# Cross-attention: where the queries' input is rounded and its remainder taken

## The diff under test

Blocks 1 and 2 leave slot 0 on both engines. In slot 4 ScalarE now rounds blocks 0 and 1 ahead of the first copy of a transpose, and block 2 behind the last one; GpSimd takes all three remainders behind the scaling of unit 4.

```diff
@@ GpSimd, slot(g, n)
-                if n == 0:
-                    if live(g + 1, G) and not (isinstance(g, int) and g == 0):
-                        x_low(g + 1, 1)
-                        x_low(g + 1, 2)
...
                 if n == 4 and live(g + 2, G):
-                    x_low(g + 2, 0)
+                    for k in range(CX):
+                        x_low(g + 2, k)
@@ ScalarE, slot(g, n), n == 0
                     copy_pT(g, n, 0)
                     copy_pT(g, n, 1)
-                    if live(g + 1, G) and not (isinstance(g, int) and g == 0):
-                        x_high(g + 1, 1)
-                        x_high(g + 1, 2)
@@ ScalarE, slot(g, n), n == 4
                         evacuate(g, ("v", 3))
+                    if live(g + 2, G):
+                        x_high(g + 2, 0)
+                        x_high(g + 2, 1)
                     copy_pT(g, n, 0)
...
                     copy_pT(g, n, 2)
                     copy_pT(g, n, 3)
                     if live(g + 2, G):
-                        x_high(g + 2, 0)
+                        x_high(g + 2, 2)
```

## The program it belongs to

```python
q = _heads(hidden_states @ to_q_w)
h_txt = _sdpa(q, _heads(ehs_txt @ to_k_w), _heads(ehs_txt @ to_v_w))          # 77 tokens
h_obj = _sdpa(q, _heads(ehs_obj @ to_k_object_w), _heads(ehs_obj @ to_v_object_w))   # 4
h_oth = _sdpa(q, _heads(ehs_oth @ to_k_others_w), _heads(ehs_oth @ to_v_others_w))   # 4
h_ip = _sdpa(q, _heads(ehs_ip @ to_k_ip_w), _heads(ehs_ip @ to_v_ip_w))       # 43
out = _merge(h_txt) + SCALE_OBJ * _merge(h_obj) + SCALE_OTH * _merge(h_oth) + SCALE_IP * _merge(h_ip)
out = out @ to_out_w + to_out_b
out = (out + residual) / RESCALE
```

## Where the time went without the edit

| what | value |
|---|---|
| time, median of 3 runs | 1521.86 us |
| the profiled execution: its time, its span | 1521.8 us, 1520.0 us |
| TensorE's granted clock, mean | 0.993 |
| busy: PE, DVE, ACT, POOL | 96%, 84%, 74%, 68% |
| x_hi, one block on ACT, median | 622 ns |
| x_lo, one block on POOL, mean | 1279 ns |
| probs_r, issue to landing, median | 2.9 us |
| TensorE's transposes in slot 1 (one group) start | 712.67 us |
| start of the x_lo block of slot 4, two groups in sequence | 700.41 and 745.41 us |

### One profiled run, no edit

One profiled execution on the slowest core, in us unless ns is written; L12 is line 12 of the kernel. 1 busy time (PEld: TensorE's weight loads), 2 busy tenths in 40 slices (PEclk: granted clock), 3 DMA queues, 4 the chain that ended last, 5 costly groups with the idle time before them and its releaser, 6 DMA issues.

```text
span 1520.0 us, 45030 instructions
## 1 busy us (share of the span) xinstructions
PE 1461.9 (96%) x15928; PEld 1297.3 (85%) x15928; DVE 1278.9 (84%) x1744; ACT 1126.9 (74%) x1926; POOL 1034.7 (68%) x1068
## 2 busy tenths in 40 slices
PE   7989999999999999999999999999999999999996
PEld 3578888988888898888898888889888889888885
DVE  2589888889888988888988988898988898898893
ACT  2267777877787787777787778777778778777874
POOL 1358767668776667776766876666777676687654
PEclk9999999999999999999999999999999999999998
DMA  8155445455545445545545544544554554554443
GB/s 287 65 185 203 174 183 187 184 193 194 192 158 215 182 166 204 195 174 192 185 177 201 194 184 165 206 181 177 194 199 170 202 185 164 206 202 175 178 169 132
DMA packets 111713, 280.47 MB, mean 185 GB/s; under 512 B 16513, under 2 KB 62018, under 8 KB 111682
## 3 DMA queue, kind: packets, MB, share of 16 engines
q1 hardware_dynamic: 111682, 280.05, 50.2%
HBM read 88.71 MB, written 23.51 MB: 74 GB/s over the span
## 4 chain that ended last, share of the span: by engine, by line
POOL 48%; issue 38%; PE 9%; DMA 2%; POOLq 1%; DVE 1%; ACT 1%; SPq 1%; ACTq 0%; DVEq 0%
POOL probs L424 26%; POOL oT L434 6%; POOL c L405 5%; POOL probs L427 4%; POOL x_lo L413 3%; PE ring_ps L873 2%; POOL k_T L457 1%; PE job_ps L1064 1%; POOL vT L470 1%; PE ring_ps L1031 1%; PE s_ps L999 1%; PE job_ps L922 1%; PE job_ps L933 1%; DMA vT<-in_cT_small 1%; DMA small_scratch<-pT 1%
## 5 line engine op out<-in xcount | busy, mean ns | idle before, releaser
L424 POOL TENSOR_TENSOR probs<-probs,rl 128x1232 f32<-128x1232 f32 x320 | 578.6, 1829 | 110.9 <-DVE rl L799 110.9
L614 ACT ACTIVATE pT<-ring_ps 128x512 f32<-128x512 f32 x640 | 380.3, 600 | 186.5 <-PE ring_ps L1031 178.8
L756 DVE TENSOR_REDUCE m_seg<-s_ps 128x16 f32<-128x1232 f32 x320 | 355.8, 1154 | 164.3 <-PE s_ps L999 162.6
L770 DVE TENSOR_TENSOR probs<-s_ps,m_seg 128x1232 f32<-128x1232 f32 x320 | 354.2, 1150 | 0.0
L788 DVE TENSOR_REDUCE l_seg<-probs 128x16 f32<-128x1232 f32 x320 | 353.1, 1148 | 0.0
L1031 PE MATMUL ring_ps<-ident_r,probs_r 128*128 128x128 f32 x2560 | 317.4, 250 | 12.9 <-DMA probs_r<-probs 7.7
L597 ACT ACTIVATE probs<-probs 128x2048 f32<-128x2048 f32 x160 | 306.4, 1915 | 1.1 <-DVE probs L774 1.0
L1031 PEld LDWEIGHTS ring_ps<-ident_r,probs_r 128*128 128x128 f32 x2560 | 283.6, 141 | 25.6 <-ACT pT L614 8.9
L922 PE MATMUL job_ps<-c,w 128*128 128x312 f32 x1860 | 304.0, 312 | 0.0
L922 PEld LDWEIGHTS job_ps<-c,w 128*128 128x128 f32 x1860 | 268.3, 188 | 11.9 <-issue 11.9
L413 POOL TENSOR_TENSOR x_lo<-x_raw,x_hi 128x512 fp32r<-128x512 f32 x93 | 117.7, 1279 | 234.7 <-ACT x_hi L591 234.7
(11 more groups left out here) (69 smaller groups left out, 1485.8 us busy)
## 6 DMA issues: line engine op xcount, KB each, us to landing
probs_r<-probs SPq DMA_DIRECT2D x320, 512.0 KB, 2.9
c_in<-in_cT SPq DMA_DIRECT2D x32, 960.0 KB, 4.7
x_raw<-in_xT SPq DMA_DIRECT2D x32, 768.0 KB, 4.5
x_res<-in_x SPq DMA_DIRECT2D x128, 160.0 KB, 3.0
out<-y_all SPq DMA_DIRECT2D x128, 160.0 KB, 3.0
small<-small_scratch SPq DMA_DIRECT2D x31, 80.0 KB, 4.3
small_scratch<-pT SPq DMA_DIRECT2D x1, 2400.0 KB, 10.2
small_k<-small_scratch SPq DMA_DIRECT2D x62, 4.0 KB, 3.6
```

Source lines behind the costliest of these rows:

```text
L424: pool.tensor_tensor(pr[:, :, a:e], pr[:, :, a:e], r[:, :, s:s + 1].broadcast_to((P, UH, e - a)), ALU.mult)
L614: act.activation(pT[:, h:h + QH, :], ring[:, :].rearrange("p (h s) -> p h s", h=QH), ACT.Copy)\
L756: dve.tensor_reduce(m_seg[:, :, k:k + 1], s_heads[:, :, a:e], axis=AX.X, op=ALU.max).then_inc(max_reduced, 1)
L770: dve.tensor_tensor(pr[:, :, a:e], s_heads[:, :, a:e], m_seg[:, :, k:k + 1].broadcast_to((P, UH, e - a)), ALU.subtract)
```

## A guess before measuring

The prediction took TensorE as the bound, with a wait in every group for the queries' last remainder. Removing 26.2 us less 1.5 us for later transfers gives 1521.9 - 24.7 = 1497.2; it predicted 1497 us, range 1493 to 1507.

## Measured

The edit saved 1.6% of the run time.

The kernel takes 1497.04 us after the change (median of 4 runs, 1495.34 to 1498.11), 1521.62 us before on the same chip. The ratio is 0.9835 with a 95% interval of 0.9818 to 0.9852, so it is 24.6 us faster. The profiled execution took 1498.11 us, its span is 1496.3 us and TensorE is busy 98% of it in place of 96%.

A forecast was written before the change was run, and what follows sets the result against it.

The forecast's parts named there:

- The limit: TensorE, each group: its only wait in every group is for the queries' last remainder, 26.2 us in 30 waits.
- The gap on ScalarE: ScalarE, slot 4: idle 1.57 us before TensorE's transposes release the copy; two roundings take 1.14 us of it.
- the rival in which the copies of slot 4 are delayed: ScalarE, slot 4: roundings do not fit, copies come 1.14 us later; about 1530 us, chance of slower 0.03.
- The order on GpSimd: GpSimd, slot 4: two remainders fit its idle time, third falls where the single one was; unit 0's scaling starts as before.
- The spare time of the next limit: Transpose of unit 0 on TensorE: its scaled half lands at about 711.2, transposes move to 711.8, leaving 0.6 us.
- late landings: Transfers of scaled unit 0 that land later: 1.5 us taken off the gain.
- the sum 26.2 - 1.5 = 24.7: Whole kernel: wait removed, 26.2 us, less 1.5 us for later transfers, gives a gain of 24.7 us.

## Review

### Why the prediction was right

**The limit was named rightly, and it is the main cause.** The prediction said that TensorE sets the time and that its only wait in every group is for the last remainder of the queries' input, which GpSimd computes behind the scaling of unit 0: 26.2 us in all. After the change this wait is absent from the trace, a group takes 44.04 us in place of 45.00, and the kernel takes 1497.04 us in place of 1521.62. With the roundings left in their new place and two of the three remainders put back behind the scaling on GpSimd, the wait came back at exactly 26.2 us and the time at 1522.29 us. With one put back there was no wait, and the time was 1496.96 us. The gain is one deadline that is now met.

**The gap on ScalarE held two roundings.** The prediction put two roundings, 1.14 us of work, into 1.57 us of idle time in slot 4. The trace after shows 1.14 us of work and 0.53 us still idle, so the rival in which the copies of slot 4 are delayed did not occur.

**The order on GpSimd.** The prediction had the first two remainders run in GpSimd's idle time of slot 4, the third where the single one had been, and the scaling of unit 0 unmoved. All three are so: the first two start at 726.36, 0.7 us behind the scaling of unit 4 and as soon as ScalarE has rounded the first, the third at 733.29, and the scaling of unit 0 starts 3.3 us before TensorE's values' products, before and after (704.20 to 707.47, 693.01 to 696.29). The remainders are ready 8.1 us before the projection (689.25 + 1.29 = 690.54 to 698.61), where some 9 were forecast. The scaling of unit 0 in the kernel before:

```profile
704.20 3.60 POOL L424 TENSOR_TENSOR probs<-probs,rl 128x1232 f32<-128x1232 f32 x2
```

**The spare time of the next limit held for most groups.** A scaled unit goes by DMA to where TensorE transposes it. The prediction gave this transfer about 0.6 us to spare and took 1.5 us off for late landings. In a middle group it had about 0.5 (697.16 + 2.9 to 700.56), and in 27 groups in the middle TensorE never waits for it. In one group ahead of them and two behind them it does, for 1.64, 1.07 and 0.73 us, 3.4 us in sum, of which 0.2 was there before, more than the 1.5 allowed. In one of them the first half of the transfer took 4.6 us from issue to landing in place of 2.9. Why it is slower there was not tried and stays open. Against that, the wait was worth 0.96 us per group and not the recorded 0.87, as the pieces around it overlap again once it is gone; over the 27 groups that is 2.4 us more. So the sum 26.2 - 1.5 = 24.7 met the measured 24.6 with two of its terms off in opposite directions; that it did so to 0.1 us is luck, as the runs after the change lie 2.8 us apart.

**What the prediction did not see.** It worked out the two halves of the change together and did not ask whether both are needed. They are not: with the roundings moved and GpSimd's remainders left as before, two of them in slot 0 behind the scaling, the kernel took 1492.83 us. With the first block rounded early, GpSimd no longer stands idle until the end of slot 4 before it takes up slot 0, so its scaling of unit 0 starts 10.0 us before the values' products of TensorE in place of 3.3, and the remainders behind it come as much sooner. Taking the block that is rounded last in that place, as the change does, keeps the old wait of GpSimd and with it the small margin of the scaled unit. In the middle this variant takes as long per group as the change, 44.05 us against 44.04, but it has none of the three late waits: TensorE's waits for the scaled units are 7.4 us in 3, against 10.7 in 6. Whether it is faster than the change by more than the runs scatter is not settled, since the intervals overlap (0.9798 to 0.9837, against 0.9818 to 0.9852).

### What to carry to other kernels

When the busiest engine has one small wait per round, find the deadline behind it and ask by how much it is missed: here 0.87 us, so one block of 1.25 us moved ahead is enough (1496.96 us) and a second brings nothing (1497.04). Before moving work ahead of something on an in-order engine, look at who waits for that something: the same two blocks cost 85 us (1607.07) when they went ahead of the scaling, whose transfer then landed too late in every group. And look at what an engine waits for at the front of its program, not only at the busy work behind it: which block comes first decided here between 1493 and 1522 us with the same work in the same slots.

### What was not expected of the hardware

With two remainders put ahead of the scaling of unit 0 in the kernel before, TensorE waited about 2.16 us once per group, and behind one such wait its granted clock was 0.55 over a stretch of 3.8 us, where it had been 1.00 ahead of it: mostly the lower of the two levels, 1.2 and 2.4 GHz. In each of the 30 groups with this wait the four transposes behind it took 0.68 to 0.75 us in place of 0.46; in the group shown, nine matmuls took 2.34 in place of 1.58, and the slower stretch cost 1.43 us beyond the wait itself. With waits of 0.86 us in every group of the kernel before, the granted clock stayed at 1.00 in the stretches around them. A wait nearly as long, 2.08 us, up to 83.63 near the start of the changed kernel, left it at 1.00 over the 3.4 us behind it. What decides between the two was not tried. The Trainium skill, "TensorE: Matmul & The Clock Gate", Part 1 on the clock gate, lists these two rates for the clock and has the lower one come with idling. The trace agrees in the 30 groups, whose slower stretch stands right behind idle time; the wait of 2.08 us shows idle time without it.
